# Reordering the head of an attention and mixture-of-experts kernel: both products of G before the second one of Q

**Profiler page.** One profiled execution on the slowest core, in us unless ns is written; L12 is line 12 of the kernel. 1 busy time (PEld: TensorE's weight loads), 2 busy tenths in 40 slices (PEclk: granted clock), 3 DMA queues, 4 the chain that ended last, 5 costly groups with the idle time before them and its releaser, 6 DMA issues.

```text
span 367.7 us, 7244 instructions
## 1 busy us (share of the span) xinstructions
PE 297.8 (81%) x2258; PEld 258.7 (70%) x2258; DVE 274.0 (75%) x1040; ACT 163.3 (44%) x361; POOL 207.8 (57%) x228
## 2 busy tenths in 40 slices
PE   3968989898989898997579999999999999970000
PEld 2746667777777787764348999999999999960000
DVE  7758878888698989896787777777777777766570
ACT  1642364736383737433324555555565555520000
POOL 3000047457777777777777767677677675546000
PEclk9999999999999999999998999999999999995555
DMA  7789999412121211110041123233332335071999
GB/s 182 218 332 405 388 422 411 134 42 86 51 74 44 77 45 61 36 53 26 17 109 45 41 58 90 79 100 98 93 102 81 97 95 176 30 264 36 381 352 293
DMA packets 38629, 52.60 MB, mean 143 GB/s; under 512 B 5238, under 2 KB 31958, under 8 KB 36544
## 3 DMA queue, kind: packets, MB, share of 16 engines
q1 hardware_dynamic: 31936, 41.43, 33.3%
q0 software_dynamic: 6656, 10.72, 9.1%
HBM read 22.95 MB, written 33.16 MB: 153 GB/s over the span
## 4 chain that ended last, share of the span: by engine, by line
PE 68%; DVE 14%; DMA 7%; issue 3%; ACT 2%; POOL 1%; SPq 1%; POOLq 0%; DVEq 0%
PE bank L755 29%; PE bank L594 4%; PE bank L550 4%; PE bank L612 4%; DMA pair_late<-shares 3%; PE bank L557 3%; PE bank L575 3%; PE bank L542 3%; DVE top_idx L1116 2%; PE bank L763 2%; DMA shares<-yo,row_tokens 2%; PE bank L525 2%; PE bank L797 2%; PE bank L584 2%; PE bank L602 2%
## 5 line engine op out<-in xcount | busy, mean ns | idle before, releaser
L485 POOL DMA_INDIRECT places<-xs,spot x128 | 125.3, 979 | 89.9 <-issue 87.7
L505 POOL DMA_INDIRECT shares<-yo,row_tokens x80 | 79.3, 991 | 39.6 <-issue 16.9
L1330 DVE SCALAR_TENSOR_TENSOR hid_lo<-bank,hid_hi 128x512 fp32r<-128x512 f32 x80 | 55.3, 692 | 20.3 <-ACT hid_hi L965 19.2
L965 ACT ACTIVATE hid_hi<-bank 128x512 fp32r<-128x512 f32 x80 | 47.9, 598 | 19.6 <-PE bank L755 14.7
L755 PE MATMUL bank<-rt_hi,w_hi 128*128 128x256 f32 x160 | 48.8, 305 | 0.0
L755 PE MATMUL bank<-hid_hi,w_hi 128*128 128x256 f32 x160 | 48.5, 303 | 0.0
L755 PE MATMUL bank<-hid_lo,w_hi 128*128 128x256 f32 x160 | 45.2, 283 | 0.0
L755 PE MATMUL bank<-rt_lo,w_hi 128*128 128x256 f32 x160 | 45.2, 283 | 0.0
L755 PE MATMUL bank<-hid_hi,w_lo 128*128 128x256 f32 x160 | 45.2, 282 | 0.0
L755 PE MATMUL bank<-rt_hi,w_lo 128*128 128x256 f32 x160 | 45.2, 282 | 0.0
L972 ACT COPY yt<-bank 128x256 f32<-128x256 f32 x40 | 14.9, 373 | 42.9 <-PE bank L755 42.9
(11 more groups left out here) (157 smaller groups left out, 641.3 us busy)
## 6 DMA issues: line engine op xcount, KB each, us to landing
shares<-zeros SPq DMA_DIRECT2D x8, 1024.0 KB, 14.7
places<-empty SPq DMA_DIRECT2D x8, 720.0 KB, 9.3
rows<-places SPq DMA_DIRECT2D x40, 144.0 KB, 2.2
xs<-in_L_attn_x_dram SPq DMA_DIRECT2D x8, 512.0 KB, 4.9
pair_early<-shares SPq DMA_DIRECT2D x4, 1024.0 KB, 5.0
pair_late<-shares SPq DMA_DIRECT2D x4, 1024.0 KB, 8.7
out_dram<-xs SPq DMA_DIRECT2D x8, 512.0 KB, 6.1
w<-L_ffn_experts_inter_dram SPq DMA_DIRECT2D x8, 256.0 KB, 7.9
```

Of the source, the lines that this page charges most:

```text
L485: g.indirect_dma_start(out=places, out_offset=bass.IndirectOffsetOnAxis(ap=spot[:, b.n, k, t:t + 1], axis=0), in_=xs[:, b.n, t, :], in_off ...
L505: g.indirect_dma_start(out=shares, out_offset=bass.IndirectOffsetOnAxis(ap=row_tokens[:, c % KEPT, k:k + 1], axis=0), in_=yo[:, c % KEPT, ...
L965: f(hid_hl[0][:, v, 2 * h:2 * h + 2, :].rearrange("p i n -> p (i n)"), bank[2 + 2 * v + h][:], ACT.Relu).then_inc(h_hi_ready, 1)
L1330: v.scalar_tensor_tensor(out=lo, in0=bank[2 + 2 * w + h][:], scalar=0.0, in1=hi.bitcast(F32), op0=ALU.max, op1=ALU.subtract).then_inc(h_lo ...
```

**Timings so far.**

| | us |
|---|---|
| median of three runs | 372.34 |
| lowest to highest | 369.05 to 376.17 |
| span of the profiled execution | 367.7 |
| PE busy | 297.8 (81%) |
| DVE busy | 274.0 (75%) |
| ACT busy | 163.3 (44%) |
| POOL busy | 207.8 (57%) |

**Reference program.**

```python
def layer(x):
    h = layernorm(x)
    q, k, v = heads(h @ w_qkv.T)                 # 16 heads of 8
    q, k = elu(q) + 1, elu(k) + 1
    kv, k_sum = k^T v, sum(k)                    # per head, over the sequence
    x = x + (q kv / max(q k_sum, 1e-6)) @ w_out.T
    h = layernorm(x)
    weights, experts = top2(softmax(h @ w_router.T + b_router))
    # capacity 1280 per expert, in order of the tokens
    return x + sum(weights * (relu(h @ w_in[e]) @ w_exp_out[e]))
```

**Patch.**

- PE, head: G of both halves before the second half of Q, KV before the second turn of the next x; the filler products (`keep_clock`) go from six to three and to another place and bank. ACT's head follows that order.
- DVE, head: the statistics of x of sequences 2 to 5 no longer stand between the stages there; sequence 2 stays (later), 3 goes behind `weigh`, and 4 to 7 go one each into steps 2 to 5 (before, 6 and 7 were both in step 2).
- Start: the first x comes in two loads with a semaphore each; every other x has its own semaphore; DVE's clearing of `zeros` moves into the head, that of `empty` behind the small ones, and `stats` is cleared only in part.

```diff
--- before.py
+++ after.py
@@ -225,7 +225,8 @@
 
 
         w_in, wr_in = sem("w_in"), sem("wr_in")
-        x_in = [sem(f"x_in{u}") for u in range(2)]
+        x_in = [sem(f"x_in{n}") for n in range(NB)]
+        x_first = [sem(f"x_first{c}") for c in range(CH)]
         const_z, const_done, payload_ids = sem("const_z"), sem("const_done"), sem("payload_ids")
         empty_set, empty_stored = sem("empty_set"), sem("empty_stored")
         ones_set = sem("ones_set")
@@ -334,19 +335,22 @@
 
         @block.sync
         def _(sp):
-            def load_x(b):
-                wait(sp, x_in[b.u], b.half * ON_QUEUE)
-                sp.dma_start(xs[:, b.n, :, 0:D], x_v[b.n]).then_inc(x_in[b.u], ON_QUEUE)
-
-            load_x(Seq.fixed(0))
+            def load_x(n):
+                if n > 2:
+                    sp.wait_ge(x_in[n - 2], ON_QUEUE)
+                sp.dma_start(xs[:, n, :, 0:D], x_v[n]).then_inc(x_in[n], ON_QUEUE)
+
+            for c in range(CH):
+                part = slice(c * TC, (c + 1) * TC)
+                sp.dma_start(xs[:, 0, part, 0:D], x_v[0, :, part]).then_inc(x_first[c], ON_QUEUE)
             sp.dma_start(w_raw[:, 0:3, :], w_qkv.rearrange("(c p) d -> p c d", p=P)).then_inc(w_in, ON_QUEUE)
             sp.dma_start(w_raw[:, 3, :], w_out).then_inc(w_in, ON_QUEUE)
             sp.dma_start(wr_raw[:], w_router).then_inc(w_in, ON_QUEUE)
             sp.dma_start(bias_e[:], b_router.rearrange("(a e) -> a e", a=1).to_broadcast([P, E])).then_inc(wr_in, ON_QUEUE)
-            load_x(Seq.fixed(1))
-            with sp.Fori(1, NB // 2) as i:
-                for u in range(2):
-                    load_x(Seq(i * 2 + u, u, i))
+            load_x(1)
+            sp.wait_ge(x_first[1], ON_QUEUE)
+            for n in range(2, NB):
+                load_x(n)
 
             sp.wait_ge(empty_set, 2)
             for e in range(E):
@@ -666,15 +670,15 @@
                 make_k(a, 1)
                 make_q(a, 0)
                 make_g(a, 0)
-                make_q(a, 1)
                 make_g(a, 1)
                 turn_x(b, 0)
-                keep_clock(6, b_o1)
                 turn_g(a)
+                make_q(a, 1)
+                make_kv(a)
                 turn_x(b, 1)
-                make_kv(a)
+                make_k(b, 0)
                 make_o(a, 0)
-                make_k(b, 0)
+                keep_clock(3, b_y)
                 make_o(a, 1)
                 turn_o(a, 0)
                 make_y(a, 0)
@@ -886,13 +890,13 @@
                 rough_root(a.shift(1 - AHEAD))
                 exp_k(a, 0)
                 exp_k(a, 1)
+                exp_q(a, 0)
                 first_norm(b, 0)
-                exp_q(a, 0)
-                exp_q(a, 1)
-                keep_xt(b, 0)
-                first_norm(b, 1)
                 keep_g(a)
                 keep_gt(a)
+                keep_xt(b, 0)
+                exp_q(a, 1)
+                first_norm(b, 1)
                 keep_xt(b, 1)
                 exp_k(b, 0)
                 keep_ot(a, 0)
@@ -977,15 +981,16 @@
         @block.vector
         def _(dve):
             v = nc.vector
+            v.memset(stats[:, 0, 0:TILES], 0.0)
+            v.memset(xn[:, :, :, D:D + 1], 1.0)
+            v.memset(seen[:], 0.0)
+            v.memset(stats[:, 1, 0:TILES], 0.0)
+            v.memset(stats[:, NB:NB + AHEAD, TILES:2 * TILES], 0.0)
+            v.memset(minus_one[:], -1.0)
+            v.memset(taken[:], 0.0).then_inc(ones_set, 1)
             v.memset(empty[:], 0.0).then_inc(empty_set, 1)
             dve.wait_ge(empty_set, 1)
             v.memset(empty[:, :, D + E:PAY].bitcast(I32), ROWS).then_inc(empty_set, 1)
-            v.memset(zeros[:], 0.0).then_inc(zeros_set, 1)
-            v.memset(xn[:, :, :, D:D + 1], 1.0)
-            v.memset(seen[:], 0.0)
-            v.memset(stats[:], 0.0)
-            v.memset(minus_one[:], -1.0)
-            v.memset(taken[:], 0.0).then_inc(ones_set, 1)
             spread_links = Chain(dve, spread_chain, 3, -AHEAD)
             newton_links = Chain(dve, newton_chain, 3, -AHEAD)
             o_links, choose_links, weigh_links, place_links = (
@@ -994,8 +999,11 @@
             def first_stats(*numbers):
 
                 for s in map(Seq.fixed, numbers):
-                    dve.wait_ge(x_in[s.u], (s.half + 1) * ON_QUEUE)
+                    if s.n > 0:
+                        dve.wait_ge(x_in[s.n], ON_QUEUE)
                     for k in range(TILES):
+                        if s.n == 0 and k % TC == 0:
+                            dve.wait_ge(x_first[k // TC], ON_QUEUE)
                         ins = v.bn_stats(stats[:, s.n, TILES + k, :], xs[:, s.n, k, 0:D])
                     ins.then_inc(stats1_ready, 1)
 
@@ -1197,17 +1205,15 @@
                 first_stats(1)
                 spread(a.shift(1 - AHEAD))
                 newton(a.shift(1 - AHEAD))
-                centre_router()
                 phi_k(a, 0)
                 phi_k(a, 1)
+                centre_router()
+                phi_q(a, 0)
                 first_stats(2)
-                phi_q(a, 0)
+                mask_kv(a)
                 phi_q(a, 1)
-                first_stats(3)
-                mask_kv(a)
-                first_stats(4)
+                v.memset(zeros[:], 0.0).then_inc(zeros_set, 1)
                 normalise_o(a, 0)
-                first_stats(5)
                 phi_k(b, 0)
                 normalise_o(a, 1)
                 residual(a, 0)
@@ -1219,6 +1225,7 @@
                 choose(a)
                 phi_q(b, 1)
                 weigh(a)
+                first_stats(3)
                 find_places(a)
 
             def low(out, x, hi):
@@ -1281,16 +1288,14 @@
                 if t == NB + 1:
                     w1_lo(7)
                 do(normalise_o, 1, 0)
-                if t == 2:
-                    first_stats(6)
+                if 2 <= t <= 5:
+                    first_stats(t + 2)
                 do(weigh, 2, first=1)
                 do(phi_k, 0, 0)
                 if t == NB:
                     w1_lo(0)
                 do(find_places, 2, first=1)
                 do(normalise_o, 1, 1)
-                if t == 2:
-                    first_stats(7)
                 if t == NB:
                     w1_lo(1)
                 do(residual, 1, 0)
```

**Effect.** Slower: a run takes 2.0% more time than it did.

| | before | after |
|---|---|---|
| median, us | 374.07 | 377.35 |
| lowest to highest, us | 369.05 to 376.17 | 374.51 to 379.44 |
| runs | 4 | 4 |
| profiled execution: own time, us | | 375.78 |
| profiled execution: span, us | 367.7 | 373.9 |

The ratio of after to before is 1.0201, with a 95% interval of 1.0126 to 1.0276. It leaves out executions more than 1.5% above the fastest of their kernel, here 375.81 and 376.17 us of the kernel before, which is why it is not the ratio of the two medians (1.009). The changed kernel is slower, by 1.3 to 2.8%; that it is more than 2% is not shown. Its four executions, 374.51, 375.78, 378.91 and 379.44 us, had mean granted clocks of 0.924, 0.924, 0.912 and 0.913: the time goes with the clock.

The account below looks back on a forecast made before the run. PE and DVE releasing each other in the first 50 us and steps 2 to 5 were taken to shift everything behind. The terms -0.2 + 0.4 + 1.3 gave +1.5 us; forecast 373.5 us, between 368.5 and 377.5 us.

Parts of the forecast that it names:

- One more load ahead of the weights delays the start by 0.4 us.: Start: one more load, 0.72 us of SP's queue, delays the weights PE's start waits for; counted as +0.4 us.
- The second product of O starts 1.2 us earlier, after 0.7 us of waiting for the next x.: Head: two statistics blocks leave the chain, 0.7 us of waiting is given back; second product of O about 1.2 us earlier.
- The statistics ahead of sequence 0's places take back 1.0 us at the next O.: Sequence 3's statistics on DVE delay the KV mask by 1.05 us; of 1.2 us gained, 0.2 us reaches the next O.
- In steps 3 to 5 the statistics delay the mask, 0.45 us a step.: Steps 3 to 5: statistics delay the mask by 1.55 us, past PE's need; 0.45 us a step, 1.3 us in three.
- The sum of the four stands for the whole, since what the first steps lose shifts everything behind.: Whole kernel: -0.2 + 0.4 + 1.3 = +1.5 us, as PE runs almost without a gap to the experts' end.
- a drop that might fall away: Part of the strongest opposite case: changed rhythm removes a granted-clock drop, ending near 368 us; faster by over 2%: chance 0.06.

**Why the prediction was wrong about the size.**

The prediction was 373.5 us, a sum of +1.5 us on before's first median of 372.34 us (which makes 373.8 and not 373.5), with 0.87 on a change within 2%; the kernel measured 377.35 us and a ratio of 1.0201, some 7 us. The direction was right, the size was not. **The main cause of the loss is time at the halved TensorE clock, brought on by the statistics of x that were moved into the steps.** With those statistics alone put back, the kernel took 369.24 us; with the statistics left where the change puts them and filler products in TensorE's gaps, 370.15 us, with the granted clock at 1.00 from 16 to 208 us of the span. Between the profiled spans of the changed kernel and of the one with the statistics put back lie 7.6 us: 2.5 us are waits for VectorE, 4.9 us are stretches at the lower clock in steps 6 and 7 and in the last step.

The kernel before loses the clock too, in some executions. Of its 44 executions beside the experiments, ten had a mean granted clock of 0.912 to 0.921 and took 376.1 to 379.1 us; the other 34 had 0.929 to 0.943 and took 368.8 to 374.9 us. The changed kernel's four had 0.912 to 0.924. At the same clock the two kernels took the same time: at 0.912 the spans were 377.1 and 377.2 us before and 377.2 us after. So what the change brought is a lower clock in each execution taken of it. With the statistics put back, one execution in ten was that low (0.917, 376.94 us).

Step by step:

- *One more load ahead of the weights delays the start by 0.4 us.* Wrong, with the opposite sign. The two halves cost 0.46 and 0.49 us of issue against 0.72 us for the whole, but the last weights landed at 5.54 and not at 6.08 us; over all profiled executions they landed at 5.54 to 6.02 us with the two halves and at 6.08 and 6.20 us with one load. The first turn of x began 1.0 us earlier (11.21 against 12.23 us), and half of that is chance: the same products ahead of it took 5.53 against 6.01 us, and from 4.96 to 6.49 us in the other executions with the changed start.
- *The second product of O starts 1.2 us earlier, after 0.7 us of waiting for the next x.* It started 0.2 us earlier, and the start alone gave 1.0 us: from the first turn of x to it the head became 0.8 us longer (18.33 against 17.50 us). The wait was mis-sized. It was 2.09 us, and behind it the clock fell to half: eight products of K took 2.08 us that take 1.16 us at full clock. With eight filler products in that wait, and the other gaps filled, the same stretch took 16.84 us: at full clock the new order of the head is worth 0.7 us, not 1.2 us.
- *The statistics ahead of sequence 0's places take back 1.0 us at the next O.* Right: from 0.2 us ahead at the second product of O the kernel fell to 0.84 us behind in step 2 (49.65 against 48.81 us), 1.0 us in all.
- *In steps 3 to 5 the statistics delay the mask, 0.45 us a step.* Right in kind and nearly in size. With full clock in both, the changed order's steps took 19.30, 19.31 and 19.35 us and the old order's 18.80, 18.81 and 18.79 us: 0.50 to 0.56 us each.
- *The sum of the four stands for the whole, since what the first steps lose shifts everything behind.* This is the step that failed. The sum took every stretch at the clock that it had before. Behind step 5 the change touches no work of TensorE or VectorE, yet in the profiled executions the changed kernel went from 0.75 us behind at O in step 6 to 5.97 us behind at the first product of the experts. With the clock kept, the sum was nearer: with all gaps filled in both kernels, the changed one took 370.15 us and the old one 369.41 us, 0.7 us apart where the sum has 1.5 us. That is partly luck, as the start had the wrong sign and the gain of the head's new order was put too high. The clock was named only as a drop that might fall away; it fell more often instead.

The clock's cost can be read off single rows. PE's timeline of the changed kernel, in step 4 and in step 6:

```profile
88.69 0.39 PE L529 MATMUL bank<-ones_bf 1*128 1x512 bf16 x1 [0.71 <-ACT xt L827]
89.00 1.16 PE L546 MATMUL bank<-w_t,xt 128*128 128x128 f32 x8
90.94 1.22 PE L579 MATMUL bank<-kvn,phiqt 128*128 128x144 f32 x8 [0.78 <-DVE on L1086]
...
127.28 0.38 PE L529 MATMUL bank<-ones_bf 1*128 1x512 bf16 x1 [0.69 <-ACT xt L827]
127.60 1.16 PE L546 MATMUL bank<-w_t,xt 128*128 128x128 f32 x8
129.54 2.26 PE L579 MATMUL bank<-kvn,phiqt 128*128 128x144 f32 x8 [0.78 <-DVE on L1086]
```

These instructions are the same in both, and the idle times ahead of them nearly so; in step 6 the clock falls, and the products of O take 2.26 us instead of 1.22 us. Steps 6 and 7 took 20.42 and 20.47 us; the same two steps at full clock, with the statistics put back, took 18.82 and 18.78 us.

The Trainium skill's page "TensorE: Matmul & The Clock Gate", section "What's actually happening", says that the array runs at one of two rates, 1.2 GHz after idleness and 2.4 GHz after activity. The rows agree on the two rates: inside a drop the granted clock is 0.50, outside it 1.00. The same section of the Trainium skill says that how many products run cold at a kernel's start varies from run to run of the same kernel. At the start the rows show such a spread in time, though not in the granted clock, which reads 1.00 there: the same eight products ahead of the first turn of x took 1.07 us in one execution and 1.95 us in another. The drops further on vary too: with fillers in the last step alone the clock fell in steps 3, 4 and 5 instead of 6 and 7, with the same instructions up to there.

What stays open: why the moved statistics bring the drops on. They widen a gap (TensorE now waits 0.33 us for the mask in steps 3 to 5) and they shift everything behind by up to 2.5 us, and the drops of the profiled execution stand in steps whose gaps did not change. A kernel that shifts the work without widening a gap was not run. How often the changed kernel would keep the clock is open as well: it has four executions, taken at another time than the experiments, and of the four of the kernel before in that measurement two were long too (375.81 and 376.17 us). Two kernels with the moved statistics that ran beside the experiments speak against mere chance: with fillers in steps 2 to 7 alone the ratio was 1.0104 (1.0052 to 1.0155), with the old order of the head alone put back 1.0068 (1.0021 to 1.0115). Nor is settled how much of the loss belongs to each drop: fillers in steps 2 to 7 alone gave 374.41 us, fillers in the last step alone 371.84 us (ratio 1.0016), and the drops moved between profiled executions.

**What to carry to other kernels.**

Before summing waits on a TensorE-bound kernel, look for stretches with a granted clock under 1.00 and for the gaps ahead of them: a change that leaves TensorE idle now and then can lose more by the clock than by the gaps. Test it by filling the gaps with products into a free bank, in the old kernel as well as in the new one; only then do the two orders compare (here 0.7 us apart instead of 2%). Read the mean granted clock beside the time of each execution, and take enough executions of both kernels, as the same kernel can lose the clock in one and keep it in the next. Work of another engine that hides in a head, where that engine has idle time, should not go into a loop whose every turn waits for that engine (here 0.5 us a turn).

**What the runs showed of the hardware that was not expected.**

- The clock was lost now and then behind short gaps: ahead of the drops in the steps TensorE had idled 0.7 and 0.8 us, and with six products of about 0.2 us a step in these gaps it stayed at 1.00 in the profiled execution.
- A drop in a step cost 1.6 to 1.7 us, the long one of the last step 3.3 us.
- Issuing a load of 512 KB in two halves let the small loads behind it land earlier: the last weights took 2.61 to 3.08 us from issue to landing in six profiled executions, against 3.28 and 3.39 us in the two with one load.
- The same products ahead of the first turn of x took from 4.96 to 6.49 us in executions of one start, so that turn came between 10.99 and 12.57 us. A gain of 1 us at the start cannot be read from one profile of each kernel.
